# Attention and mixture-of-experts kernel: first norm in three groups, direct query rounding on ScalarE, first keys by VectorE and ScalarE

## What was changed

The first norm is made for batches 0-1, 2-3 and 4-7 instead of 0-1 and 2-7. The statistics of batches 2-7, which VectorE took in one run before the first maxima, are spread between the maxima of batches 0 and 1. ScalarE writes the two high terms of batches 0, 1 and 2; VectorE makes the low terms of 0 and 2. VectorE makes the key parts of batch 0, between the moments and the rstd steps, ScalarE their first padded half by four scaled copies, GpSimd the other half. On ScalarE half of the constant rows (`k_ones`) and the later key roundings move behind the copy of batch 1's first query fill.

```
--- before.py
+++ after.py
@@ -177,11 +177,12 @@
         bias_ready, moments_ready, log_ready, guess_ready = (sem("bias_ready"), sem("moments_ready"), sem("log_ready"),
                                                              sem("guess_ready"))
         cleared, k_ones_ready = sem("cleared"), sem("k_ones_ready")
+        k_first_hi_ready, k_first_ready, k_pad_first_ready = sem("k_first_hi_ready"), sem("k_first_ready"), sem("k_pad_first_ready")
         k_hi_ready, k_less_ready, k_parts_ready, k_pad_ready, v_ready = (
             sem("k_hi_ready"), sem("k_less_ready"), sem("k_parts_ready"), sem("k_pad_ready"), sem("v_ready"))
         q_norm_ready, q_hi_ready, q_lo_ready, q_split_ready = (sem("q_norm_ready"), sem("q_hi_ready"), sem("q_lo_ready"),
                                                                sem("q_split_ready"))
-        q_first_ready, q_second_hi_ready = sem("q_first_ready"), sem("q_second_hi_ready")
+        q_first_ready, q_direct_hi_ready = [sem(f"q_first_ready{n}") for n in range(2)], sem("q_direct_hi_ready")
         t1_done, t1_copied = sem("t1_done"), sem("t1_copied")
         s_done, s_reduced = sem("s_done"), sem("s_reduced")
         shift_hi_ready, shift_ready = sem("shift_hi_ready"), sem("shift_ready")
@@ -316,7 +317,8 @@
             def queries(b, p, f):
 
                 if f == 0 and isinstance(b, int) and b < DIRECT:
-                    pe.wait_ge(q_first_ready, b + 1)
+                    pe.wait_ge(q_direct_hi_ready, 2 * (b + 1))
+                    pe.wait_ge(q_first_ready[p], b // 2 + 1)
                 elif f == 0:
                     pe.wait_ge(q_split_ready, b - DIRECT + 1)
                 wait_reuse(pe, t1_copied, FILLS * b + f)
@@ -339,7 +341,10 @@
 
                 half, g = divmod(n, GROUP)
                 if g == 0:
-                    pe.wait_ge(k_pad_ready, KVH * b + half + 1)
+                    if isinstance(b, int) and b == 0 and half == 0:
+                        pe.wait_ge(k_pad_first_ready, KV4)
+                    else:
+                        pe.wait_ge(k_pad_ready, KVH * b + half)
                     pe.wait_ge(t1_copied, FILLS * b + half + 1)
                 wait_reuse(pe, s_reduced, KV * b + last_use(p, n) + 1)
                 pe.matmul(ps[:, SCORE_BANK[p][n], :], qT[p][0:QROWS, half, g, :],
@@ -622,10 +627,14 @@
                 eng.wait_ge(q_norm_ready, end)
                 eng.activation(q_hi[:, first - DIRECT:end - DIRECT, :], xn[:, first:end, :], ACT.Copy).then_inc(q_hi_ready, 1)
 
-            def attention(i, step, late=True, more=True, splits=(), guess=False):
+            def attention(i, step, late=True, more=True, splits=(), guess=False, direct=False):
 
                 b, p = 2 * i + step, step % 2
+                if direct:
+                    direct_hi(b + 1, 1 - p, 0)
                 weights_of(b - 1, range(0, 2))
+                if direct:
+                    direct_hi(b + 1, 1 - p, 2)
                 copy_queries(b, p, 1)
                 if late:
                     values_of(b - 2)
@@ -633,7 +642,7 @@
                 copy_shift(b - 1, 1 - p)
                 weights_of(b - 1, range(3, 4))
                 if guess:
-                    guess_of(2, 1, slice(0, B // 2))
+                    guess_of(3, 1, slice(0, B // 2))
                 weights_of(b - 1, range(4, 6))
                 for n in splits[1:]:
                     q_hi_of(n - 1)
@@ -697,28 +706,45 @@
             eng.preload_act_table_set("natural_log_exp_and_others")
             eng.wait_ge(bias_ready, 2)
             guess_of(0, 0, slice(0, EARLY))
-            k_hi_of(0)
+            def direct_hi(b, p, term):
+
+                eng.wait_ge(q_norm_ready, b + 1)
+                if b > 1:
+                    eng.wait_ge(t1_done, FILLS * (b - 1))
+                eng.activation(qsplit[p][:, :, term, :], xn[:, b, :].rearrange("p (h d) -> p h d", d=HD),
+                               ACT.Copy).then_inc(q_direct_hi_ready, 1)
+
+            def k_ones(n):
+
+                eng.activation(k_pad[n][QROWS:KROWS, :, :, :], own_shift.unsqueeze(1).unsqueeze(3)
+                               .to_broadcast([SROWS, KVH, KV4, P]), ACT.Copy).then_inc(k_ones_ready, 1)
+
             eng.wait_ge(ident_loaded, 16)
             eng.activation(ident_r[:, :], ident, ACT.Copy).then_inc(ident_r_ready, 1)
+            eng.wait_ge(masks_loaded, 16 * (KV4 + 2))
+            eng.wait_ge(k_first_ready, 1)
+            for k in range(KV4):
+                eng.activation(k_pad[0][0:QROWS, 0, k, :], k_parts[0:QROWS, 0, 0:P], ACT.Copy, scale=own[:, k:k + 1]) \
+                   .then_inc(k_pad_first_ready, 1)
             k_hi_of(1)
-            eng.wait_ge(masks_loaded, 16 * (KV4 + 2))
-            for n in range(2):
-                eng.activation(k_pad[n][QROWS:KROWS, :, :, :], own_shift.unsqueeze(1).unsqueeze(3)
-                               .to_broadcast([SROWS, KVH, KV4, P]), ACT.Copy).then_inc(k_ones_ready, 1)
-            eng.wait_ge(q_norm_ready, 2)
-            for term in (0, 2):
-                eng.activation(qsplit[1][:, :, term, :], xn[:, 1, :].rearrange("p (h d) -> p h d", d=HD),
-                               ACT.Copy).then_inc(q_second_hi_ready, 1)
-            for f in range(FILLS):
-                copy_queries(0, 0, f)
-            guess_of(1, 0, slice(EARLY, B))
-            for n in range(EARLY, len(KEY_PARTS)):
+            direct_hi(0, 0, 0)
+            direct_hi(0, 0, 2)
+            direct_hi(1, 1, 0)
+            copy_queries(0, 0, 0)
+            direct_hi(1, 1, 2)
+            copy_queries(0, 0, 1)
+            k_ones(0)
+            k_hi_of(2)
+            guess_of(1, 0, slice(EARLY, 4))
+            copy_queries(1, 1, 0)
+            k_ones(1)
+            for n in range(EARLY + 1, len(KEY_PARTS)):
                 k_hi_of(n)
             for j in (-2, -1):
                 w1_hi_of(0, j)
                 w2_hi_of(0, j)
-            copy_queries(1, 1, 0)
-            attention(0, 1, late=False, splits=(0,))
+            attention(0, 1, late=False, splits=(0,), direct=True)
+            guess_of(2, 0, slice(4, B))
             attention(1, 0, splits=(1, 2))
             with eng.Fori(*PAIRS_B) as i:
                 for step in (1, 2):
@@ -755,7 +781,7 @@
             logitT_of(0)
             w1_hi_of(0, 1)
             eng.wait_ge(pv_done, KVH * B)
-            guess_of(3, 1, slice(B // 2, B))
+            guess_of(4, 1, slice(B // 2, B))
             relu_half_of(0, 0)
             relu_half_of(1, 0)
             xT_hi_of(2)
@@ -847,18 +873,11 @@
             def normed(b):
                 return xn[:, b, :].rearrange("p (h d) -> p h d", d=HD)
 
-            def split_hi(b, p):
+            def split_lo(b, p):
                 dve.wait_ge(q_norm_ready, b + 1)
-                dve.tensor_copy(qsplit[p][:, :, 0, :], normed(b)).then_inc(vec, 1)
-                steps[0] += 1
-
-            def split_dup(b, p):
-                dve.tensor_copy(qsplit[p][:, :, 2, :], normed(b))
-
-            def split_lo(b, p):
-                dve.wait_ge(vec, steps[0])
+                dve.wait_ge(q_direct_hi_ready, 2 * b + 1)
                 dve.tensor_tensor(qsplit[p][:, :, 1, :], normed(b), qsplit[p][:, :, 0, :].bitcast(F32), ALU.subtract) \
-                   .then_inc(q_first_ready, 1)
+                   .then_inc(q_first_ready[p], 1)
 
             dve.wait_ge(x_loaded[0], 16)
             for b in range(EARLY):
@@ -867,14 +886,18 @@
             for b in range(EARLY):
                 last = dve.bn_aggr(ln_mv[0][:, b, :], ln_stat[:, b, :])
             last.then_inc(moments_ready, 1)
+            dve.wait_ge(k_loaded[0], 16 * KV4)
+            dve.tensor_copy(k_hi[0:QROWS, 0:1, :], krep[0:QROWS, 0:1, :]).then_inc(k_first_hi_ready, 1)
+            dve.wait_ge(masks_loaded, 16 * (KV4 + 2))
+            dve.wait_ge(k_first_hi_ready, 1)
+            dve.scalar_tensor_tensor(out=k_parts[0:QROWS, 0, :], in0=k_hi[0:QROWS, 0, :].bitcast(F32), scalar=coef,
+                                     in1=krep[0:QROWS, 0, :], op0=ALU.mult, op1=ALU.add).then_inc(k_first_ready, 1)
             dve.wait_ge(moments_ready, 1)
             rstd(0, slice(0, EARLY), 0, ln1_ready)
             dve.wait_ge(ln1_ready, 1)
             queries(0)
-            split_hi(0, 0)
-            split_dup(0, 0)
+            queries(1)
             split_lo(0, 0)
-            queries(1)
 
             def maxima(b, p, n):
 
@@ -941,35 +964,48 @@
                     dve.wait_ge(ln2_stat_ready, B // 2)
                     aggregates(1, 0, B // 2)
                 elif 2 <= n < 2 + RSTD_STEPS:
-                    some_steps(1, slice(0, B // 2), 2, range(n - 2, n - 1), ln2_ready)
+                    some_steps(1, slice(0, B // 2), 3, range(n - 2, n - 1), ln2_ready)
 
             def first_norm_steps(n):
 
                 if n == 0:
-                    dve.wait_ge(ln1_stat_ready, 1)
-                    aggregates(0, EARLY, B)
-                elif 2 <= n < 2 + RSTD_STEPS:
```

(61 more changed lines are left out.)

## What the kernel has to compute

```
x = x + xattn(layernorm(x), ctx, ctx)      # x (8, 128, 256), ctx (8, 128, 64)
x = x + ffn(layernorm(x))                  # shared MLP + 32 experts, top 6, relu squared

xattn: 32 query heads in 8 key/value heads of width 8
    scores  = einsum("bkgsd,bktd->bkgst", qh, kh) / sqrt(8)
    weights = softmax(scores)
    out     = einsum("bkgst,bktd->bkgsd", weights, vh)
layernorm: (x - mean) / sqrt(var + 1e-5)
```

## Baseline

| | |
|---|---|
| median of 3 runs | 300.02 us (299.28 to 302.64) |
| profiled execution | 301.93 us, its span 300.1 us |
| busy share: TensorE / VectorE / ScalarE / GpSimd | 94% / 61% / 64% / 39% |
| TensorE idle | 7.5 to 10.8 us |
| granted TensorE clock | 1.00 to 10.8 us, 0.50 from 12.4 to 18.8 us, then 1.00 |
| VectorE busy, 22 to 28 us and 28 to 36 us | 5.68 of 6 us, 7.31 of 8 us |
| ScalarE busy, 22 to 28 us and 28 to 36 us | 4.55 of 6 us, 6.77 of 8 us |
| GpSimd busy, 36 to 46 us | 9.63 of 10 us |
| TensorE busy, 36 to 46 us and 46 to 60 us | 8.30 of 10 us, 13.91 of 14 us |

### Profiler output for the unedited kernel

One profiled execution on the slowest core, in us unless ns is written; L12 is line 12 of the kernel. 1 busy time (PEld: TensorE's weight loads), 2 busy tenths in 40 slices (PEclk: granted clock), 3 DMA queues, 4 the chain that ended last, 5 costly groups with the idle time before them and its releaser, 6 DMA issues.

```text
span 300.1 us, 4532 instructions
## 1 busy us (share of the span) xinstructions
PE 280.8 (94%) x1322; PEld 206.6 (69%) x1322; DVE 184.5 (61%) x316; ACT 191.4 (64%) x301; POOL 118.1 (39%) x186
## 2 busy tenths in 40 slices
PE   8498989999998998999999999999999999999794
PEld 6374555555445776788888888888888888888573
DVE  3988976779738795466446456355365364463834
ACT  4377886878785456486666765765765766666531
POOL 2765896556253172253323323332332332221210
PEclk9779999999999999999999999999999999999799
DMA  5910000000012001574533433444444335732103
GB/s 170 239 61 2 1 2 2 0 0 0 0 35 73 0 20 52 200 219 144 174 129 128 165 137 118 164 140 146 134 140 161 125 134 165 255 110 82 38 0 140
DMA packets 16430, 30.05 MB, mean 100 GB/s; under 512 B 2368, under 2 KB 11200, under 8 KB 16288
## 3 DMA queue, kind: packets, MB, share of 16 engines
q1 hardware_dynamic: 16272, 29.69, 30.5%
q10 hardware_dynamic: 144, 0.20, 0.2%
HBM read 28.70 MB, written 1.18 MB: 100 GB/s over the span
## 4 chain that ended last, share of the span: by engine, by line
PE 74%; DVE 12%; ACT 4%; issue 4%; POOL 4%; DMA 1%; DVEq 0%; ACTq 0%; POOLq 0%
PE ps L507 29%; PE ps L477 27%; PE ps L376 5%; PE ps L345 4%; PE ps L365 3%; DVE shift L884 2%; PE ps L326 1%; DMA x_all<-x_in 1%; ACT probs L611 1%; PE ps L416 1%; PE ps L354 1%; DVE xn L843 1%; POOL q_lo L1228 1%; POOL w_lo L1195 1%; PE ps L438 1%
## 5 line engine op out<-in xcount | busy, mean ns | idle before, releaser
L1106 DVE TENSOR_TENSOR act<-probs,gate_bc 128x1024 f32<-128x1024 f32 x30 | 37.2, 1240 | 80.1 <-ACT probs L670 72.4
L1111 DVE TENSOR_TENSOR act_lo<-act,act_hi 128x1024 fp32r<-128x1024 f32 x33 | 54.4, 1648 | 3.6 <-ACT act_hi L682 3.6
L507 PE MATMUL ps<-act_hi,w_hi 128*128 128x512 f32 x136 | 54.0, 397 | 2.4 <-DVE act_lo L1111 2.2
L1195 POOL TENSOR_TENSOR w_lo<-w_raw,w_hi 128x256 fp32r<-128x256 f32 x32 | 31.7, 990 | 59.4 <-ACT w_hi L652 59.4
L507 PE MATMUL ps<-act_lo,w_hi 128*128 128x512 f32 x136 | 54.0, 397 | 0.0
L507 PE MATMUL ps<-act_hi,w_lo 128*128 128x512 f32 x136 | 53.7, 395 | 0.0
L1200 POOL TENSOR_TENSOR w_lo<-w_raw,w_hi 128x256 fp32r<-128x256 f32 x34 | 26.9, 790 | 63.6 <-ACT w_hi L657 63.6
L477 PE MATMUL ps<-xT_hi,w_hi 128*128 128x512 f32 x128 | 51.0, 398 | 0.5 <-POOL w_lo L1195 0.5
L477 PE MATMUL ps<-xT_lo,w_hi 128*128 128x512 f32 x128 | 50.6, 396 | 0.0
L477 PE MATMUL ps<-xT_hi,w_lo 128*128 128x512 f32 x128 | 50.6, 395 | 0.0
L884 DVE TENSOR_REDUCE shift<-ps 128x4 f32<-128x512 f32 x64 | 42.6, 681 | 10.2 <-PE ps L345 9.3
(11 more groups left out here) (126 smaller groups left out, 354.8 us busy)
## 6 DMA issues: line engine op xcount, KB each, us to landing
gate_bc<-gate_scratch SPq DMA_DIRECT2D x30, 512.0 KB, 3.6
w_raw<-w_in SPq DMA_DIRECT2D x68, 128.0 KB, 2.1
v_all<-v_in SPq DMA_DIRECT2D x1, 1024.0 KB, 10.2
krep<-gate_scratch SPq DMA_DIRECT2D x2, 512.0 KB, 4.5
out<-x_all SPq DMA_DIRECT2D x4, 256.0 KB, 2.2
x_all<-x_in SPq DMA_DIRECT2D x1, 768.0 KB, 5.6
krep<-krep_in SPq DMA_DIRECT2D x4, 144.0 KB
x_all<-x_in SPq DMA_DIRECT2D x1, 256.0 KB, 3.7
```

The source lines that it names most:

```text
L507: last = pe.matmul(ps[:, 2 * c + h, :], w[p][:, c, :], a[p][:, toks], start=first and k == 0, stop=final and k == 2)
L1106: dve.tensor_tensor(act[p][:, :], hid[:, slot, :], gates, ALU.mult).then_inc(act_done, 1)
L1111: dve.tensor_tensor(act_lo[p][:, :], act[p][:, :], act_hi[p][:, :].bitcast(F32), ALU.subtract) \
L1195: pool.tensor_tensor(lo[:, :, :], w1_raw[j % 2][:, :, :], hi[:, :, :].bitcast(F32), ALU.subtract) \
```

## On the chip

Change in run time: +0.75%.

The changed kernel takes 302.83 us (median of 22 runs, 301.51 to 303.99) against 300.31 us for the kernel before in the same rounds; the ratio is 1.0075 with a 95% interval of 1.0054 to 1.0097. It is slower by about 2.5 us, where 1.3 us less was forecast.

What follows compares the result with a forecast made beforehand. The start was taken as bound by serial preparation, then GpSimd's almost full queue from 29.7 to about 45.6 us. Terms: 1.8 - 0.7 + 0.4 = 1.5 us, 1.3 kept; likeliest 298.7 us, range 297.2 to 300.6.

Steps and rivals of the forecast that it cites:

- The earlier first score: At the start: ScalarE copies replace two VectorE copies, transposes start near 9.4 us, first score starts 1.8 us earlier.
- The charge in the turns of batches 0 and 1: Six bn_stats now sit between maxima, two in batch 0, four in batch 1, on nearly full VectorE: 0.7 us lost.
- a milder drop there: TensorE clock at half from 12.4 to 18.8 us: less drop would give little, since maxima pace scores too.
- ScalarE's backlog: k_ones, key and weight roundings, 3.3 us, behind batch 1's query copy; expected to meet about 3.5 us of slack.
- the strongest way to slower: Backlog starts near 17.5 us, first exponentials at 21.7, batch 1 scores stall: near 301.5 us; slower by over 1% given 0.06.
- the rival: ScalarE's late backlog stalls batch 1 scores, with VectorE's added statistics: near 301.5 us; slower by over 1% given 0.06.
- The third group in batch 2's turn: Ahead of the divide, five 0.17 us steps and one xn replace four xn on VectorE: 0.4 us back.
- The pass-through to the end: GpSimd's queue, almost full from 29.7 to 45.6 us, isn't shortened, so its shift reaches the end: 1.5 us, 1.3 kept.

Runs made afterwards that it cites:

- the first experiments: Four follow-ups: changed kernel with norm in two groups, idle stretch filled, or ScalarE work moved; kernel before with three groups. Kernel before took 301.27 us beside them.

## Afterwards

### Why the prediction was wrong

The change made the kernel slower by 0.75% (302.83 against 300.31 us). The earlier first score is worth about 1.9 us, and two losses of 1.4 and 1.9 us, beside about 0.7 us of added work that had been charged, more than consume it. The larger one comes from the norm in three groups instead of two (batches 2 to 7 split into 2-3 and 4-7): its small steps and late normalised queries load VectorE in the turn of batch 2, TensorE waits for it, and TensorE's clock then falls to half. The other is a half TensorE clock in the turn of batch 1, behind an idle time ahead of the first exponentials. With the norm alone put back into two groups, the stretch of batch 2 fell from 17.68 to 15.79 us and the time to that of the kernel before (ratio 1.0003, 0.9967 to 1.0038); with nothing but the idle time filled by matmuls, it fell as far (0.9990, 0.9954 to 1.0027). The norm in three groups alone, put into the kernel before, took 303.99 us against 301.27 (ratio 1.0116, 1.0034 to 1.0198).

The prediction added up 1.8 us for the first score, less 0.7 for the turns of batches 0 and 1, plus 0.4 in the turn of batch 2. Measured at the same marks it was 2.26, less 2.06, less 1.90: a second residual 1.70 us later instead of 1.5 earlier.

**The earlier first score (1.8 us forecast): right.** It came 2.26 us earlier, at 10.18 us, of which 0.39 us is the input that landed earlier. VectorE's key work filled idle time of it, and two ScalarE copies of some 0.35 us took the place of VectorE copies of 1.08 and 1.13 us.

**The charge in the turns of batches 0 and 1 (0.7 us forecast): too small, for want of the clock.** The mark at the end of batch 1's turn, GpSimd's first q_lo, moved from 29.70 to 29.50 us only, so 2.06 us was lost. TensorE was idle for 2.12 us ahead of the first exponentials and its granted clock was 0.50 from 20.4 to 27 us, where the kernel before had 1.00. With that idle stretch filled by nine matmuls on zeros, and nothing else changed, the clock stayed at 1.00 in that stretch and the mark came at 28.09: 1.41 us is the clock, and the 0.65 us that are left are what had been charged. The prediction looked at the clock only where it was low before (12.4 to 18.8 us), called a milder drop there worth little, and didn't ask whether the drop would move. It moved from batch 0's turn to batch 1's, where shifted scores stand in the place of the fillers: in the chain of waits the scores and shifted scores there follow each other at 0.43 us each, against 0.23 to 0.24 at full clock, and TensorE is the limit. The Trainium skill (TensorE: Matmul & The Clock Gate, Part 1: The HAM clock gate) says that the throttled clock of 1.2 GHz is the default and that activity releases the full 2.4 GHz. The trace agrees in that 0.50 and 1.00 are the only levels that last and that matmuls in the idle stretch kept the clock at 1.00.

**ScalarE's backlog (called harmless, and named as the strongest way to slower): partly so.** That way to slower had the first exponentials at 21.7 us, the scores of batch 1 stalled behind them, and 301.5 us. The first exponentials started at 20.17 us, and TensorE did stall. With the weight roundings and the query copies moved behind the exponentials they started at 17.86 and the mark came 0.91 us earlier, at 28.59; the clock fell nonetheless (0.55 from 20.4 to 27 us), with no idle time of TensorE above 0.82 us ahead of it, and the kernel took 301.74 us (ratio 1.0038). So the rival had the right engine, and came within 1.4 us of the measured time partly by luck: it left out the clock and the norm.

**The third group in batch 2's turn (0.4 us back forecast): the wrong sign, and the step that failed.** The sum took the small steps at 0.17 us and an xn (the normalised input of one batch) at 0.41 us. In the turn of batch 2 the five steps took 0.80, 0.15, 0.41, 0.16 and 0.98 us and the four xn 0.31, 0.40, 1.22 and 1.24 us: 5.67 us together, where the kernel before has four xn in 2.29 us (0.52, 0.53, 0.42, 0.82). The long ones run beside GpSimd operations of 1.0 to 1.3 us and end with them or 0.15 us later. The stretch from GpSimd's q_lo to the second residual grew from 15.78 to 17.68 us; with the norm in two groups it was 15.79. The prediction also counted only up to the divide of batch 0, where the loss was 0.81 us (5.85 to 6.66 us from q_lo to the first residual). Three of the four xn now come behind the divide, two of them in front of the copy of the shift rows for which TensorE then waited 1.41 us. Behind that wait its clock was at 0.50 from 41 to 44 us, where the kernel before had 1.00. With the norm in three groups put into the kernel before, TensorE waited 1.30 us at the same place, the clock stayed at 1.00, and the stretch took 16.70 us: about 0.9 of the 1.90 us is VectorE's load, about 1.0 the half clock behind it. GpSimd had been the limit from 35.5 to 45.5 us; in the changed kernel VectorE is up to 39.5 us, and then TensorE. It is not ScalarE's wait for those xn: with that wait moved to the end of the turn the stretch took 18.03 us and the kernel 303.01 us (ratio 1.0086).

On what VectorE shares with GpSimd: the Trainium skill (GPSIMD Engine Reference, 1. Specifications) says that the SBUF interfaces are shared, and that VectorE's instructions with two SBUF inputs or in a two-port mode contend. The trace agrees for the step with two SBUF inputs: it took 0.98 us beside GpSimd's k_pad, and 0.17 us in the kernel before with GpSimd idle. An xn took 1.22 and 0.40 us, but no row shows in which mode it ran. The maxima, read from PSUM, stayed at 0.68 us and the statistics at 0.42. The rows for this were in the trace of the kernel before: its first rounded copy took 1.08 us beside GpSimd and 0.29 us in a later turn. The prediction used that on the side of the gain and not on the side of the cost.

**The losses are separate.** With both the norm in two groups and the idle stretch filled, the second residual came at 43.56 us: 3.62 us ahead of the changed kernel and 1.92 us ahead of the kernel before. What stays open is how much of it reaches the end on average: in the trace of that kernel 2.05 us still stand at TensorE's last long idle time (279.21 against 281.26 us), but its median was 300.19 us, ratio 0.9988 (0.9947 to 1.0028).

**The pass-through to the end: right for the traces.** The last long idle time of TensorE ends at 281.26 us in the kernel before and at 282.66 in the changed one, 1.40 us later, against 1.70 at the second residual. In all eight traces that end lies 235.5 to 236.0 us behind the second residual. In the medians the loss is 2.5 us.

### What to carry to other kernels

When small vector operations are moved, price each at its place: here a step of 0.16 us took 0.98 beside a long GpSimd operation, and only operations that read PSUM or are statistics kept their price. Then ask what a wait of TensorE will do to its clock: here that about doubled what VectorE's load cost. A queue that is started earlier than the engines behind it can follow may only move TensorE's idle time, and with it the stretch at half clock, to where more matmuls stand; look at what the clock will do after the stretch that one mends. A change of several parts whose sum is near zero is best tried part by part: here the preparation of the first score was worth 1.9 us, and the norm in three groups, made alone in the kernel before, put the second residual back by 3.3 us.

### What the runs showed of the hardware

VectorE's five steps on 128 x 4 elements took 0.15 to 0.98 us in one trace, the two long ones ending with GpSimd's k_pad beside them (31.26 and 31.23 us, 34.06 and 34.04), so the size of an operation says little of its price there.

How long TensorE was idle doesn't settle whether its clock falls. Behind a wait of 1.40 to 1.45 us in batch 2's turn it fell in four traces, behind one of 1.30 us in a fifth it didn't; in batch 1's turn it fell with no idle time above 0.82 us since the first score. What decides it was not found here.

TensorE's clock near the end differs between executions. All eight traces have an idle time of 2.23 us 17 to 19 us before the end. In four of them, the kernel before (300.1 - 281.26) and the changed one (301.5 - 282.66) among them, 18.84 to 18.90 us followed it, with the clock at half for a while; in the other four 17.33 to 17.39 us followed, with the norm in two groups 17.38 (298.8 - 281.42), and the clock was 1.00 from 281 to 287 us. The times of the kernel before lie in two groups: of 25 runs beside the first experiments ten took 299.09 to 299.62 us at a mean clock of 0.987 to 0.993, and fifteen 301.18 to 302.71 us at 0.980 to 0.981. A median can fall in either, so the marks inside the trace separate these variants better than the totals. That the drop near the end makes the two groups is argued from these numbers; it was not tried. The timeline of the kernel before has it so, and that of the norm in two groups below:

```profile
281.26 0.47 PE L507 MATMUL ps<-act_hi,w_hi 128*128 128x512 f32 x1 [2.23 <-DVE act_lo L1111]
```

```profile
281.42 0.47 PE L512 MATMUL ps<-act_hi,w_hi 128*128 128x512 f32 x1 [2.23 <-DVE act_lo L1128]
```
